# Count products three slots later, the attention fold in one piece, turned identities in three idle stretches, turned tiles copied first

**Profile.** One profiled execution on the slowest core, in us unless ns is written; L12 is line 12 of the kernel. 1 busy time (PEld: TensorE's weight loads), 2 busy tenths in 40 slices (PEclk: granted clock), 3 DMA queues, 4 the chain that ended last, 5 costly groups with the idle time before them and its releaser, 6 DMA issues. The chain is left out here.

```text
span 1044.4 us, 17702 instructions
## 1 busy us (share of the span) xinstructions
PE 983.4 (94%) x6671; PEld 743.7 (71%) x6671; DVE 861.8 (83%) x1224; ACT 483.9 (46%) x785; POOL 244.6 (23%) x341
## 2 busy tenths in 40 slices
PE   5989999998999999979999998999987999999897
PEld 4555666656566666669999998544437999999663
DVE  4998989505579997789899992699999999999845
ACT  1112222324466666854765764411105676667270
POOL 3010202002234886341122120011002222121023
PEclk9989999998999999989999999999998999999789
DMA  8302121017154200359999992856428999998003
GB/s 272 98 3 81 41 60 41 20 30 260 54 161 117 71 25 33 122 99 228 257 239 216 239 213 44 238 146 141 125 88 210 214 205 197 196 251 176 1 1 98
DMA packets 44495, 138.69 MB, mean 133 GB/s; under 512 B 7153, under 2 KB 12705, under 8 KB 41626
## 3 DMA queue, kind: packets, MB, share of 16 engines
q0 software_dynamic: 15952, 63.60, 30.0%
q1 hardware_dynamic: 25684, 68.73, 21.0%
q10 hardware_dynamic: 2794, 5.50, 1.5%
HBM read 66.81 MB, written 19.81 MB: 83 GB/s over the span
## 5 line engine op out<-in xcount | busy, mean ns | idle before, releaser
L1511 PE MATMUL p_sums<-h,work 125*125 (+1 forms) x1300 | 147.5, 275 | 5.3 <-ACT work L1458 5.3
L1511 PE MATMUL p_sums<-h,counts_then_work 125*125 (+1 forms) x1300 | 147.8, 275 | 2.7 <-ACT counts_then_work L1458 2.7
L1511 PEld LDWEIGHTS p_sums<-h,work 125*125 125x125 f32 x1300 | 146.2, 189 | 5.6 <-issue 5.6
L1511 PEld LDWEIGHTS p_sums<-h,counts_then_work 125*125 125x125 f32 x1300 | 146.4, 189 | 3.0 <-issue 2.9
L984 ACT ACTIVATE relu_scores<-p_scores 125x500 f32<-125x500 f32 x200 | 102.9, 594 | 78.8 <-PE p_scores L1133 78.8
L1458 ACT ACTIVATE counts_then_work<-counts_then_work,a_src_times_slope 125x1250 f32<-125x1250 f32 x80 | 106.7, 1336 | 70.5 <-DMA counts_then_work<-weights_then_logs 42.4
L1458 ACT ACTIVATE work<-work,a_src_times_slope 125x1250 f32<-125x1250 f32 x79 | 103.3, 1335 | 51.3 <-DVE work L1348 26.1
L1343 DVE SCALAR_TENSOR_TENSOR counts_then_work<-weights_then_shift_rows,a_src_times_rest 128x1250 f32<-128x1250 f32 x80 | 118.4, 1512 | 1.5 <-PE p_sums L1511 1.3
L1343 DVE SCALAR_TENSOR_TENSOR work<-weights_then_shift_rows,a_src_times_rest 128x1250 f32<-128x1250 f32 x76 | 112.6, 1515 | 5.4 <-PEq L813 3.1
L1147 PE MATMUL p_heads<-relu_scores,v 125*64 125x250 f32 x800 | 95.4, 380 | 0.0
L1043 DVE CUSTOM_DVE_ANT_0 weights_then_logs<-weights_then_logs 125x1250 bf16<-125x1250 f32 x40 | 62.0, 1550 | 26.3 <-ACT weights_then_logs L966 22.9
(11 more groups left out here) (324 smaller groups left out, 1479.6 us busy)
## 6 DMA issues: line engine op xcount, KB each, us to landing
counts_then_work<-weights_then_logs POOLq DMA_DIRECT2D x48, 625.0 KB, 8.6
weights_then_shift_rows<-shift_rows SPq DMA_DIRECT2D x16, 1250.0 KB, 7.7
work<-weights_then_logs POOLq DMA_DIRECT2D x31, 625.0 KB, 8.8
weights_then_logs<-a_src_rows SPq DMA_DIRECT2D x8, 625.0 KB, 14.6
h_rows<-weights_then_logs SPq DMA_DIRECT2D x10, 451.5 KB
counts_then_work<-a_src_rows SPq DMA_DIRECT2D x7, 625.0 KB, 3.7
h<-h_rows SPq DMA_DIRECT2D x3, 1128.8 KB
weights_x<-in_L_mix_w_qkv ACTq DMA_DIRECT2D x3, 1024.0 KB, 17.3
```

The costliest lines, as they stand in the source:

```text
L1511: last = pe.matmul(p_o[i][d // PB][0:R, d % PB * OW:(d % PB + 1) * OW], p[j][0:R, d * R:(d + 1) * R], values, start=j == 0 and d % PB == 0 ...
```

**Timings so far.**

| | us |
|---|---|
| median of 3 runs | 1042.48 (1041.56 to 1046.48) |
| the profiled execution, its own time | 1046.16 |
| its span in the trace | 1044.4 |
| busy PE | 983.4 (94%) |
| busy DVE | 861.8 (83%) |
| busy ACT | 483.9 (46%) |
| busy POOL | 244.6 (23%) |
| share of the chain that ended last: L2076 | 2.1% |
| share of the chain that ended last: L2086 | 1.6% |
| granted TensorE clock, mean | 0.971 |

**Task.**

```python
def gat_conv(x, src, dst, W, att_src, att_dst, bias, heads, out_ch):
    h = (x @ W).reshape(N, heads, out_ch)
    a_src = jnp.einsum('nhc,hc->nh', h, att_src)
    a_dst = jnp.einsum('nhc,hc->nh', h, att_dst)
    e = leaky_relu(a_src[src] + a_dst[dst], 0.2)
    ...                                   # softmax over the edges of each target
    msg = h[src] * alpha[:, :, None]
    return segment_sum(msg, dst).reshape(N, heads * out_ch) + bias
def gnn(x):                               # 8 heads of 128, then 8 heads of 64
    h = relu(gat_conv(x, ..., W1, ...))
    return log_softmax(gat_conv(h, ..., W2, ...), axis=1)
def mix(x):                               # 8 heads of 64
    q, k, v = split(x @ w_qkv)
    attn = relu(einsum('bhid,bhjd->bhij', q, k) * SCALE)
    return layernorm(einsum('bhij,bhjd->bhid', attn, v)) @ w_out + b_out
def ffn(x):                               # 64 experts, the best 2, 512 places each
    probs, idx = top_k(softmax(x @ router_w.T), 2)
    ...                                   # places by expert; a token over 512 is dropped
    return sum over the kept choices of p * (gelu(x @ w1.T + b1) @ w2.T + b2)
xn = layernorm(x)
x = x + gnn(xn) + mix(xn)
out = x + ffn(layernorm(x))
```

**Change tried.**

- FIRST_COUNT goes from 7 to 10: every count product stands three slots later on PE, and so do ACT's copies of finished counts and the tally.
- FIRST_AT puts all eight pieces of the fold behind batch 2, where four of them stood.
- `keep_clock(pe, unused, ident, times)` turns the 128 x 128 identity into a tile that nothing reads: 20 times at the end of `attend` on PE (the p_s tiles grow from 125 to 128 partitions for it, and their users take the first 125), 24 times in place of twelve at the end of the second `gat_sums`, and 30 times in the FFN behind `hidden(0, m)`, into a bank of p_h that is not in use yet.
- ACT in the FFN copies the three turned tiles of group 0 first, and then makes the seven copies.

```diff
-    FIRST_COUNT = 7
+    FIRST_COUNT = 10
...
-    FIRST_AT = {2: ((0, 0), (0, 1), (0, 2), (0, 3)), 3: ((1, 0),), 4: ((1, 1),), 5: ((1, 2),), 6: ((1, 3),)}
+    FIRST_AT = {2: tuple((j, k) for j in range(2) for k in range(KC))}
...
-        p_s = [ps(f"p_scores{i}", [R, BANK]) for i in range(4)]
+        p_s = [ps(f"p_scores{i}", [128, BANK]) for i in range(4)]
...
                 values(n)
+            keep_clock(pe, p_s[0], ident, 20)
+
+
+def keep_clock(pe, unused, ident, times):
+
+    for _ in range(times):
+        pe.transpose(unused[:, 0:128], ident[:, :], ident[:, :])
...
                 pe.wait_ge(sums_out, (H + 1) * T)
-                for _ in range(WARM_UP):
-                    pe.transpose(p_o[0][0][:, 0:128], ident[:, :], ident[:, :])
+                keep_clock(pe, p_o[0][0], ident, 24)
...
                 hidden(0, m)
+            keep_clock(pe, p_h[2 + KF - 1], ident, 30)
             for g in range(1, NG):
...
-            act.wait_ge(last_inv_ready, 1)
-            for t in range(LOT, T):
-                act.activation(x1[:, t, f.early:D], last_raw[:, t - LOT, 0:s.C2], ACT.Copy, scale=last_inv[:, t - LOT:t - LOT + 1])\
-                   .then_inc(last_out, 1)
             for g, (t0, t1) in enumerate(GROUPS):
                 for t in range(t0, t1):
                     keep_xT(t)
+                if g == 0:
+                    act.wait_ge(last_inv_ready, 1)
+                    for t in range(LOT, T):
+                        act.activation(x1[:, t, f.early:D], last_raw[:, t - LOT, 0:s.C2], ACT.Copy,
+                                       scale=last_inv[:, t - LOT:t - LOT + 1]).then_inc(last_out, 1)
                 for t in range(t0, t1):
                     exp(t)
```

More of the change, by code:

```diff
@@ L1132, in scores @@
                     for e in range(2):
-                        last = pe.matmul(p_s[n % 2 * 2 + e][:, j * P2:(j + 1) * P2],
+                        last = pe.matmul(p_s[n % 2 * 2 + e][0:R, j * P2:(j + 1) * P2],
                                          QK[M // 2 + p][e * C:(e + 1) * C, (2 * jj + j) * R:(2 * jj + j + 1) * R],
@@ L1282, in gat_sums @@
             f.xn_ready, f.neg_ready = sem("xn_ready"), sem("neg_peak_ready")
-            LATE, WARM_UP = 3, 12
+            LATE = 3
             last_raw = f.last_raw.rearrange("p (d w) -> p d w", w=W)
```

2 lines of the change are left out of this document (1 added, 1 removed).

**After the run.** Faster: a run takes 0.95% less time than it did.

In 20 executions each, side by side, the kernel before has a median of 1045.72 us (1041.56 to 1049.77) and the changed kernel 1038.24 us (1025.93 to 1044.23). The ratio is 0.9905, 95% interval 0.9883 to 0.9926: faster by about 1%, or 7.5 us of median. With all 20 the means give 0.9910. The forecast was 1035.5 with a range of 1029.5 to 1041.5, and 1032 to 1037.5 for its own case.

What follows compares the result with a forecast made beforehand. PE, busy 94% of the span, was taken to wait on DVE in `project`. From 1046.16 us, less 11.2 and 1.5, came 1033.4, or 1036 if the clock falls earlier: forecast 1035.5, range 1029.5 to 1041.5.

Steps and rivals of the forecast that it cites:

- its own case: FFN clock falls where it fell or a little earlier, ahead of router 2: 1035.5 us, 1032 to 1037.5, chance 0.35.
- The project part: In `project`, later counts and the fold behind batch 2 remove PE's two waits and half clock: 11.2 us, range 9 to 12.
- wait of 0.4 us at batch 4: In `project`, PE newly waits for DVE's batch 4 of the one-hots: −0.4 us, 0 to 1.
- batch 6 kept its spare: In `project`, batch 6 had 0.6 us to spare, eaten if DVE's normalise waits about a microsecond for POOL.
- The twenty: Identities behind attend cost nothing in PE's wait and bring 0, bounds −1 to +1; PE's wait near 497 grows.
- The twenty-four: Identities before the FFN, twelve more taking 1.3 us: no cost, and the clock full when the FFN starts.
- fourth rival: Turned identities hold no clock; it falls at 976.8 as before, hidden 0 ends near 991: 1042 to 1046, chance 0.04.
- The copies: In the FFN, ACT's turned tiles first let turn 3 start at 991.4 instead of 992.89: 1.5 us.
- The clock behind turn 3: From turn 3 to hidden 1 in the FFN, the clock level alone decides among 1030, 1035.5 and 1040.
- 1030, 1035.5 and 1040: FFN clock holds through hidden 1 (chance 0.28), falls ahead of router 2 (0.35), or falls behind the thirty turns (0.26).
- the first case: The clock holds through hidden 1 in the FFN, 3.4 us less: 1030.0 us, chance 0.28.
- The rival on the turned identities: In the FFN, turned identities hold no clock, as the skill's rule says: 1042 to 1046 us, chance 0.04.

Runs made afterwards that it cites:

- project part: Kernel before with only FIRST_COUNT = 10 and the fold in one piece behind batch 2: 1031.14 us, ratio 0.9878.
- rest alone: Changed kernel with counts and fold where they stood before, keeping only the turned identities and the copies behind the turned tiles: 1044.68 us, ratio 1.0000.
- waits filled: Changed kernel with 48 FFN identities for 30, one more behind each turn of tiles 3 to 9, five ahead of routers 1 and 2: 1030.69 us, ratio 0.9869.
- the 48: Changed kernel with 48 identities in place of 30 in the FFN: 1032.35 us, ratio 0.9873.
- project part and copies: Project part plus ACT's copies behind the turned tiles, twelve identities ahead of the FFN and none within it: 1031.82 us, ratio 0.9841.
- no twenty: Changed kernel without the 20 identities behind attend: 1031.30 us, ratio 0.9889.
- project part again: Same kernel as the project part, timed once more beside the whole change on the same chip: 1030.47 us, ratio 0.9874.

**Why the prediction was right, and where it was not.**

**The project part was right by its steps.** 11.2 us were forecast. Attend starts at 228.0 to 228.9 us in the eleven traces with it, and at 239.7 and 240.7 in those of the rest alone and of before: 11.8 us by the middles. Both waits went, as did the half clock behind them, slot 17 came at 83.66 (83.9 said), and normalise waited for POOL (1.52 us). Two small things came out otherwise: the wait of 0.4 us at batch 4 did not come, and batch 6 kept its spare, a microsecond, where the forecast had it eaten. One later wait for a batch of one-hots stays as it was: 1.05 us at 162.8 in the kernel before, 1.03 us at 163.2 now.

**The twenty were sized right, at 0, and placed wrong.** The prediction had PE wait longer at the wait that the earlier trace rows shows near 497. In the trace of the changed kernel that wait is 2.78 us, not about 5. There the clock was at 0.50 for 3.4 us at the stage's start in spite of the twenty, so PE had little lead; in the rest alone, where PE had it, it is lost at the sixtieth product, where ACT's tile isn't ready.

**The twenty-four did what was said in two traces of seven.** The clock was to be full when the FFN starts, and to hidden 0's end. In the traces of the changed kernel and of the one with the waits filled it was. In the five others with twenty-four it fell 2.5 to 4.6 us behind the block's start, for 3.4, 6.8 and three times 10.2 us; with twelve it fell in all seven, for 10.2 us six times and 13.7 once (before). The prediction priced such a fall (turn 3 up to 4.6 us later) but gave it a chance only within its fourth rival, 0.04.

**The copies were the step that failed.** The term of 1.5 us was the distance from turn 3 at 992.89 to DVE's tile at 991.3. It compares with one execution, in which the clock came back late. In five other executions of that code the clock came back 3 us sooner, hidden 0 ended when the tile was ready, and the term is 0 to 0.4 us: it was mis-sized. The profiled execution of the changed kernel even shows −1.46, just as worked out; this only repeats the comparison with the same execution.

**The clock behind turn 3 decides within the FFN, as said, but its chances were said for the wrong comparison.** 1030, 1035.5 and 1040 were given as cases of the changed kernel, and its 20 executions lie in all three: seven below 1035, six from 1035 to 1039, seven above 1040. Whether the FFN or the first `gat_sums` put each of them there is not known. What was not said is that the kernel without these steps mostly stays in the first case: the project part's 12 executions end at 1034.9. The prediction took it that the lower runs of before have no fall like that at 1004, and yet counted from the one execution that has it, so that the forecast's case kept a fall; of six traces with that order of the copies, that one alone shows it ahead of or in hidden 1. So the middle forecast came out 2.7 us from the median by a right term of 11.2 us and a middle over the changed kernel's spread, and that is luck in part: 1038.24 lies outside the 1032 to 1037.5 of the forecast's own case. "Faster" was put at under 1037.3, from a median of 1042.48 over 3 executions; the median is above that, and the kernel is faster because 20 executions of the kernel before have 1045.72. That is also why it did no harm to count from an execution of 1046.16.

**The rival on the turned identities.** That they hold no clock is not borne out. In the kernel with the waits filled the level was 1.00 in both of these windows of its FFN, with 48 identities in a row from 975.2 to 980.6:

```profile
...
964.70:980.00 15.30, 14.21 (x96) 11.74 (x97) 14.20 (x50) 5.87 (x17) 1.18 (x4) 1.00 0.00 1
980.00:1004.00 24.00, 23.61 (x150) 17.53 (x149) 13.53 (x55) 18.44 (x50) 5.41 (x4) 1.00 0.00 1
...
```

The rule of the Trainium skill, "TensorE: Matmul & The Clock Gate", section "Part 4: PE-mode transpose", that transposes don't count as a busy PE, is again not what this case shows. But they don't guard the stretch behind them either, as the 48 show.

**What was given back between**, +5.3 us in the stages from attend to the second `gat_sums`, was not in the sum, which had 0 for the twenty in the first `gat_sums` and nothing for the other stages. In the first `gat_sums` both traces have the long wait and the fall behind it, and the changed kernel's wait is the longer (4.38 against 2.72 us). `second_layer` goes with the clock too: it takes 131.9 to 132.0 us in the three traces that have 0.6 us of it or less at 0.50 (before, rest alone, filled waits), and 132.6 to 133.8 in the eleven that have 3.2 to 7.5 us; what makes it fall there was not followed. A part of what `attend` gives back is named below. Why the medians show the project part about 2 us better than its 12 us at attend's start stays open.

**What to carry to other kernels.**

Where an engine waits twice for another one that has the time, look for what stands between the items it waits for, and give that engine a head start in the waiting engine's program order; check the order for a cycle first, since moving one of the two alone may deadlock or only move the wait. A term that is read off one execution in which TensorE was at half clock is a term against that execution: look at the same stretch in several before you put a number on an edit there. An engine that is made early in front of a fixed arrival gains nothing, and at a clock that depends on what it did just before it can lose: turn 3 came 1.1, 2.6 and 4.6 us late in three traces with identities ahead of it. Before a difference of some microseconds is put down to an edit, compare the stages that the edit doesn't touch as well.

**What the runs showed of the hardware.**

DVE's custom instruction L1043 in `attend`, which takes 1.46 us, took 2.2 to 3.0 us five to eight times out of 80 in each trace, each time with one of POOL's ten L932 (an addition of 125 x 512 elements) beside it. Beside others it kept its 1.46 us, and there POOL's addition took longer than its 1.28 us (2.51 over an L1043 of 1.45, in the project part and copies). DVE's and POOL's timelines in the project part alone:

```profile
...
292.19 1.46 DVE L1043 CUSTOM_DVE_ANT_0 see_junk<-weights_then_logs 125x1250 bf16<-125x1250 f32 x1 [0.30 <-DVE mix_rstd L166]
...
293.58 2.71 DVE L1043 CUSTOM_DVE_ANT_0 weights_then_logs<-weights_then_logs 125x1250 bf16<-125x1250 f32 x1
...
297.60 1.45 DVE L1043 CUSTOM_DVE_ANT_0 weights_then_logs<-weights_then_logs 125x1250 bf16<-125x1250 f32 x1
...
298.98 2.51 DVE L1043 CUSTOM_DVE_ANT_0 see_junk<-weights_then_logs 125x1250 bf16<-125x1250 f32 x1
...
```

```profile
...
293.67 1.28 POOL L932 TENSOR_TENSOR weights_x<-weights_x 125x512 f32<-125x512 f32 x1
...
298.76 1.42 POOL L932 TENSOR_TENSOR weights_x<-weights_x 125x512 f32<-125x512 f32 x1
...
```

The two long ones at 293.58 and 298.98 lie over POOL's two additions at 293.67 and 298.76, and are longer by 1.25 and 1.05 us, about as long as POOL was at its addition meanwhile (1.28 and 1.20). L1043 reads two tiles of SBUF. The Trainium skill, "SBUF — State Buffer", section "Who interferes with whom", says that a DVE instruction with two SBUF inputs contends with a GpSimd instruction that reads SBUF, and that one blocks while the other has the shared port; these rows agree. Which of the two waits can't be told from them beforehand: in the first pair DVE started 0.09 us ahead and is the longer one all the same. Which of DVE's instructions POOL's ten additions hit depends on when POOL's DMAs land, since the program waits for them, so it can shift when `project` gets shorter. Over the 80 instructions of L1043, what they took beyond 1.455 us each adds up to 6.5 to 7.0 us in five of the fourteen traces (before, rest alone, no twenty, filled waits, project part again), and there attend takes 218.2 to 218.6 us; in the other nine it is 8.1 to 9.9 us, and attend takes 219.2 to 221.7. So a part of what `project` gains may be given back by chance of placement. That is not shown: within the nine the two don't go together (8.1 with 221.7, 9.7 with 219.2), and no run moved POOL's additions alone.

The other thing is that the identities move the clock but don't govern it. With twenty of them the low stretch at the start of the first `gat_sums` was shorter in six traces of seven (0 to 3.4 us for 6.8), and with twenty-four that at the FFN's start in four of seven (0 to 6.8 us for 10.2); in the others it was as long as without. And with the same code in the FFN and the same twelve identities, PE's low stretches there differ from execution to execution, and that alone moved the FFN from 64.2 us (block's start to the span's end, project part again) to 68.9 (before).
